# Softmax weights of the first attention written into 12 blocks of 128 columns, with 12 transposes a batch

### Which function is being tuned?

```python
def _L0_xattn_ref(q, k, v, Wq, bq, Wk, bk, Wv, bv, Wo, bo):
    N_HEAD, D_MODEL, D_K, D_V, D_O = (16, 128, 64, 64, 128)
    b, n_q, _ = q.shape                                  # 32, 128
    qh = (q @ Wq + bq).reshape(b, -1, N_HEAD, D_K)
    kh = (k @ Wk + bk).reshape(b, -1, N_HEAD, D_K)       # 77 rows
    vh = (v @ Wv + bv).reshape(b, -1, N_HEAD, D_V)
    scores = jnp.einsum('bqhd,bkhd->bhqk', qh, kh) / scale
    attn = jax.nn.softmax(scores, axis=-1)
    out = jnp.einsum('bhqk,bkhd->bqhd', attn, vh).reshape(b, n_q, N_HEAD * D_V)
    return out @ Wo + bo

x = x + _L0_xattn_ref(_layernorm(x), ctx_1024, ctx_1024, ...)
x = x + _L0_ffn_ref(_layernorm(x), ...)
x = x + _L1_xattn_ref(_layernorm(x), ctx_1024, ctx_1024, mask_SxS2_ik0, ...)
x = x + _L1_ffn_ref(_layernorm(x), ...)
```

### What does the change do?

GpSimd no longer scales `sc` in place. It writes into a new tile `packed` of 12 blocks of 128 columns: columns 0 to 76 of block h hold head h (0 to 11); columns 96 to 127 hold a piece of 32 keys of one of the heads 12 to 15, three pieces to a head, so that the third reaches past the 77 keys into a zeroed border of 32 columns behind `sc`. Columns 77 to 95 are set to zero once. The pieces are written by an operation of their own ahead of the two halves, which are now of six heads. TensorE transposes 12 blocks of 128 columns, in three groups of four. ScalarE copies each group twice: 77 rows into `pT` as before, and rows 96 and on into the rows of the fourth part of `pT` that the piece belongs to. The waits follow: the counts of the transposes (three a batch), of the copies (six a batch), and GpSimd's wait for the last transposes of the batch before, since `packed` exists once. Value product (0, 1), which writes the bank of the last group, waits for both of its copies.

```diff
--- before.py
+++ after.py
@@ -36,6 +36,7 @@
 SF = 512
 GROUP = 4
 HALF_HEADS = NH // 2
+WHOLE = 12
 EPS = 1e-5
 SMALL_LOADS = 10
 TURN = 8
@@ -178,7 +179,9 @@
         ckeys = kbd[:, :, :, :].rearrange("p s c n -> p s (c n)")
         qk_w = qT[:, :, :].rearrange("p c q -> p (c q)")
         vv = sb("vv", [SK, 2, C0 * P])
-        sc = sb("sc", [P, 2, NH * SK])
+        sc_slots = sb("sc", [P, 2, NH * SK + 32])
+        sc = sc_slots[:, :, 0:NH * SK]
+        packed = sb("packed", [P, WHOLE, P])
         smax = sb("smax", [P, 2, NH])
         ssum = sb("ssum", [P, 2, NH])
         rinv = sb("rinv", [P, 2, NH])
@@ -242,7 +245,7 @@
         xrows1 = nc.dram_tensor("xrows1", (L1.tiles * P, D), F32, kind="Internal").ap()
         yrows1 = nc.dram_tensor("yrows1", (L1.tiles * P, D), F32, kind="Internal").ap()
 
-        r_scratch = sc[:, :, :].rearrange("p s n -> p (s n)")
+        r_scratch = sc_slots[:, :, :].rearrange("p s n -> p (s n)")
         xg = r_scratch[:, 0:TURN * D].rearrange("p (t d) -> p t d", d=D)
         ysb = r_scratch[:, TURN * D:2 * TURN * D].rearrange("p (t d) -> p t d", d=D)
         xgT = qT[:, 0:2, :]
@@ -416,10 +419,16 @@
             def normalise(b, s):
 
                 pool.wait_ge(rinv_done, b + 1)
+                if b:
+                    pool.wait_ge(t_ready, 3 * b)
+                split = bass.AP(sc_slots[:, s, WHOLE * SK:].tensor, sc_slots[:, s, WHOLE * SK:].offset,
+                                [list(sc_slots[:, s, :].ap[0]), [32, 3], [SK, 4], [1, 32]])
+                nc.gpsimd.tensor_tensor(packed[:, :, 96:P].rearrange("p (c g) k -> p c g k", c=3), split,
+                                        rinv[:, s, WHOLE:NH].unsqueeze(1).unsqueeze(3).broadcast_to([P, 3, 4, 32]), ALU.mult)
                 for k in range(2):
-                    p = sc[:, s, k * HALF_HEADS * SK:(k + 1) * HALF_HEADS * SK].rearrange("p (h k) -> p h k", h=HALF_HEADS)
-                    nc.gpsimd.tensor_tensor(p, p, rinv[:, s, k * HALF_HEADS:(k + 1) * HALF_HEADS].unsqueeze(2)
-                                            .broadcast_to([P, HALF_HEADS, SK]), ALU.mult).then_inc(p_done, 1)
+                    lo, hi = k * WHOLE // 2, (k + 1) * WHOLE // 2
+                    nc.gpsimd.tensor_tensor(packed[:, lo:hi, 0:SK], sc[:, s, lo * SK:hi * SK].rearrange("p (h k) -> p h k", k=SK),
+                                            rinv[:, s, lo:hi].unsqueeze(2).broadcast_to([P, WHOLE // 2, SK]), ALU.mult).then_inc(p_done, 1)
 
             def root(turn, n, var, done):
                 pool.wait_ge(var, turn + 1)
@@ -437,6 +446,9 @@
             root(0, 2, var_ready, rstd_ready)
             pool.wait_ge(ld["ctx"], 16)
             copy_contexts(0)
+            nc.gpsimd.memset(packed[:, :, :], 0.0).then_inc(zeros_set, 1)
+            nc.gpsimd.memset(sc_slots[:, :, NH * SK:], 0.0).then_inc(zeros_set, 1)
+            pool.wait_ge(zeros_set, 3)
             normalise(0, 0)
             for i in range(PAIRS - 1):
                 g = i // 2 - 2 if i % 2 == 0 else -1
@@ -660,8 +672,10 @@
                     nc.scalar.copy(vv[:, s, n * 512:(n + 1) * 512], ps[0:SK, bank, :]).then_inc(v_done, 1)
 
             def move_pT(b, g):
-                act.wait_ge(t_ready, 4 * b + g + 1)
+                act.wait_ge(t_ready, 3 * b + g + 1)
                 nc.scalar.copy(pT[:, g, :], ps[0:SK, TB + g % 2, :]).then_inc(pt_done, 1)
+                n = min(32, SK - 32 * g)
+                nc.scalar.copy(pT[32 * g:32 * g + n, 3, :], ps[96:96 + n, TB + g % 2, :]).then_inc(pt_done, 1)
 
             def move_oT(b, half):
                 act.wait_ge(ot_ready, 2 * b + half + 1)
@@ -679,7 +693,6 @@
                 move_pT(b0, 1)
                 move_pT(b0, 2)
                 move_oT(b0, 0)
-                move_pT(b0, 3)
                 move_oT(b0, 1)
                 move_xT(i + 1, inputs=not last, results=not first)
                 exponentials(b1, 1)
@@ -691,7 +704,6 @@
                     move_v(b0 + 2, 0, (0,))
                 move_pT(b1, 2)
                 move_oT(b1, 0)
-                move_pT(b1, 3)
                 if not last:
                     exponentials(b0 + 2, 0)
                 move_oT(b1, 1)
@@ -976,7 +988,7 @@
             def subtract_max(b, s):
                 dve.wait_ge(s_ready, b + 1)
                 if not (isinstance(b, int) and b < 2):
-                    dve.wait_ge(t_ready, 4 * b - 4)
+                    dve.wait_ge(p_done, 2 * b - 2)
                 lo = ps[:, 0:2, 0:6 * SK].rearrange("p a (h k) -> p a h k", h=6)
                 hi = ps[:, 2, 0:4 * SK].rearrange("p (h k) -> p h k", h=4)
                 nc.vector.tensor_reduce(smax[:, s, 0:12].rearrange("p (a h) -> p a h", a=2), lo, AX_X, ALU.max)
@@ -1133,7 +1145,7 @@
             dve.wait_ge(L0.rank_ready, 1)
             positions()
             places(PAIRS // 2 - 1)
-            dve.wait_ge(t_ready, 4 * NB)
+            dve.wait_ge(p_done, 2 * NB)
             tile_tables()
             result_weights()
 
@@ -1453,17 +1465,16 @@
                     mm.then_inc(s_ready, 1)
 
             def transpose_probs(b, s, g):
-                if g % 2 == 0:
-                    pe.wait_ge(p_done, 2 * b + g // 2 + 1)
-                if g >= 2:
-                    pe.wait_ge(pt_done, 4 * b + g - 1)
+                if g < 2:
+                    pe.wait_ge(p_done, 2 * b + g + 1)
+                else:
+                    pe.wait_ge(pt_done, 6 * b + 2)
                 for k in range(4):
-                    h = 4 * g + k
-                    mm = nc.tensor.transpose(ps[0:SK, TB + g % 2, k * P:(k + 1) * P], sc[:, s, h * SK:(h + 1) * SK], ident[:, :])
+                    mm = nc.tensor.transpose(ps[:, TB + g % 2, k * P:(k + 1) * P], packed[:, 4 * g + k, :], ident[:, :])
                 mm.then_inc(t_ready, 1)
 
             def weigh_values(b, s, g):
-                pe.wait_ge(pt_done, 4 * b + g + 1)
+                pe.wait_ge(pt_done, 6 * b + (2 * g + 1 if g < 3 else 6))
                 for k in range(4):
                     h = 4 * g + k
                     lo = 64 * (h % 2)
@@ -1483,7 +1494,6 @@
                 weigh_values(b, s, 0)
                 transpose_probs(b, s, 2)
                 weigh_values(b, s, 1)
-                transpose_probs(b, s, 3)
 
             def attend_end(b, s):
                 weigh_values(b, s, 2)
@@ -1529,7 +1539,7 @@
                 turn_rows(i + 1, inputs=not last, results=not first)
                 project(b0, (wo_done, b0) if not first else (bias_added, 1))
                 if not last:
-                    keys(i + 1, [None, None, (pt_done, 4 * b0 + 3), (wo_done, b0 + 1), (k_done, 3 * i + 4), (k_done_act, 3 * i + 4)])
+                    keys(i + 1, [None, None, (pt_done, 6 * b0 + 6), (wo_done, b0 + 1), (k_done, 3 * i + 4), (k_done_act, 3 * i + 4)])
                 if not first:
                     router_logits(i - 1, i + 1, place)
                 if not last:
@@ -1545,10 +1555,10 @@
                     pe.wait_ge(k_done_act, 3 * i + 6)
                 attend_middle(b1, 1)
                 if not last:
-                    value_half(0, 1, (pt_done, 4 * b1 + 3))
+                    value_half(0, 1, (pt_done, 6 * b1 + 6))
                 attend_end(b1, 1)
                 if not last:
-                    value_half(1, 0, (pt_done, 4 * b1 + 4))
+                    value_half(1, 0, (pt_done, 6 * b1 + 4))
                     value_half(1, 1, (ot_done, 2 * b1 + 1))
                 else:
                     project(b1, (wo_done, b1))
```

### What does the profiler show before the change?

How to read it: one execution, slowest core, us unless ns; L and a number is a source line. 1 busy time by engine, 2 the same in 40 slices (tenths; PEclk the granted TensorE clock), 3 DMA queues, 4 the chain that set the end, 5 groups by cost and what they waited for, 6 DMA issues and landing times.

```text
span 1107.3 us, 25056 instructions
## 1 busy us (share of the span) xinstructions
PE 997.0 (90%) x7952; PEld 764.7 (69%) x7952; DVE 621.9 (56%) x1398; ACT 515.6 (47%) x1073; POOL 569.5 (51%) x705
## 2 busy tenths in 40 slices
PE   6899999999999997199999995799999998897993
PEld 5677777777777776099999994456666665465862
DVE  4557676767576764322222222899999985742223
ACT  2555555555555553044444442356666665322630
POOL 0222253334435253545555555788888753375656
PEclk9999999999999998599999997699999999998997
DMA  9711122221112121311111111011111101012524
GB/s 321 261 46 46 46 64 65 67 77 54 54 54 62 47 65 56 103 38 48 47 47 47 47 41 39 24 35 48 47 47 42 39 25 44 13 51 71 145 63 122
DMA packets 99328, 73.61 MB, mean 66 GB/s; under 512 B 8464, under 2 KB 92688, under 8 KB 99024
## 3 DMA queue, kind: packets, MB, share of 16 engines
q1 hardware_dynamic: 93136, 60.39, 17.9%
q0 software_dynamic: 6144, 12.60, 4.1%
HBM read 30.49 MB, written 38.27 MB: 62 GB/s over the span
## 4 chain that ended last, share of the span: by engine, by line
PE 69%; DVE 11%; POOL 8%; issue 5%; ACT 4%; DMA 2%; DVEq 1%; SPq 0%; POOLq 0%; ACTq 0%
PE ps L1630 14%; PE ps L1643 7%; PE ps L1434 6%; PE ps L1715 5%; PE ps L1451 5%; PE ps L1462 5%; PE ps L1471 4%; PE ps L1497 4%; PE ps L1439 3%; POOL xrows L467 3%; PE ps L1721 3%; POOL ew L629 3%; PE ps L1703 2%; ACT pT L765 2%; PE ps L1622 1%
## 5 line engine op out<-in xcount | busy, mean ns | idle before, releaser
L421 POOL TENSOR_TENSOR sc<-sc,rinv 128x616 f32<-128x616 f32 x64 | 76.5, 1216 | 222.6 <-DVE rinv L996 222.6
L1224 DVE TENSOR_TENSOR kbd<-ps,qT 128x512 f32<-128x512 f32 (+1 forms) x96 | 60.0, 625 | 209.0 <-PE ps L1630 202.4
L1630 PE MATMUL ps<-qT,rows_all 128*128 128x128 f32 x1344 | 171.8, 280 | 2.3 <-ACT qT L724 1.7
L1630 PEld LDWEIGHTS ps<-qT,rows_all 128*128 128x128 f32 x1344 | 161.1, 195 | 7.6 <-ACT qT L724 6.5
L479 POOL COPY rows_all<-ew 128x1024 f32 (+1 forms) x120 | 93.0, 786 | 111.1 <-PE ps L1630 105.1
L664 ACT COPY pT<-ps 77x512 f32<-77x512 f32 x128 | 71.4, 582 | 116.6 <-PE ps L1462 116.6
L1643 PE MATMUL ps<-rows_all,kbd 128*128 128x128 f32 x672 | 91.3, 276 | 0.1
L765 ACT COPY pT<-ps 77x512 f32<-77x512 f32 x128 | 71.0, 578 | 42.8 <-PE ps L1715 41.9
L531 POOL TENSOR_TENSOR sc<-sc,rinv 128x616 f32<-128x616 f32 x64 | 76.9, 1222 | 24.7 <-DVE rinv L1292 24.6
L1471 PEld LDWEIGHTS ps<-pT,vv 77*64 77x64 f32 x1024 | 54.2, 137 | 47.6 <-issue 25.3
L1643 PEld LDWEIGHTS ps<-rows_all,kbd 128*128 128x128 f32 x672 | 83.0, 193 | 0.5 <-DVE kbd L1224 0.3
(11 more groups left out here) (211 smaller groups left out, 1935.1 us busy)
## 6 DMA issues: line engine op xcount, KB each, us to landing
yrows<-zeros SPq DMA_DIRECT2D x16, 1088.0 KB, 5.6
ew<-in_ew SPq DMA_DIRECT2D x1, 6144.0 KB, 19.2
sc<-xrows SPq DMA_DIRECT2D x72, 64.0 KB, 1.8
yrows<-sc SPq DMA_DIRECT2D x72, 64.0 KB, 1.5
rows_all<-xf SPq DMA_DIRECT2D x32, 128.0 KB
ew<-in_late SPq DMA_DIRECT2D x15, 256.0 KB, 3.0
xrows<-zeros SPq DMA_DIRECT2D x1, 3072.0 KB, 16.1
sc<-xrows SPq DMA_DIRECT2D x12, 256.0 KB, 2.8
```

The source lines that it names most:

```text
L421: nc.gpsimd.tensor_tensor(p, p, rinv[:, s, k * HALF_HEADS:(k + 1) * HALF_HEADS].unsqueeze(2) .broadcast_to([P, HALF_HEADS, SK]), ALU.mult) ...
L1630: mm = nc.tensor.matmul(ps[:, bank, o:o + P], step_in[:, s, at:at + P], xgT[:, s, k * P:(k + 1) * P], start=True, stop=True)
```

### What were the times without the change?

| | before |
|---|---|
| median of three runs | 1113.3 us |
| profiled execution, own time | 1109.19 us |
| span of the profile | 1107.3 us |
| granted TensorE clock, whole span | 0.958 |
| TensorE matmul busy | 997.0 us (90%) |
| ScalarE busy | 515.6 us (47%) |
| GpSimd busy | 569.5 us (51%) |
| VectorE busy | 621.9 us (56%) |
| stretch from 200 to 300 us, in the first attention: TensorE / ScalarE / GpSimd busy | 99.36 / 55.23 / 38.31 us |
| granted clock in that stretch | 1.00 |

### What was predicted before the run?

TensorE was taken to bound the first attention unless a wait replaced its work; 0.6 us saved a pair against ScalarE and GpSimd delays netted likeliest +0.15 us a pair, +2.5 us in all: 1116 us, range 1104 to 1128.

### What happened to the run time?

Slower: a run takes 1.5% more time than it did.

The changed kernel took 1129.33 us (median of four runs, 1124.05 to 1138.85) beside 1114.67 us of the kernel before (median of four runs). The ratio is 1.0147 with a 95% interval of 1.0079 to 1.0214: slower by about 1.5%, just outside the range that was given.

What follows compares the result with a forecast made beforehand.

Steps and rivals of the forecast that it cites:

- what bounds, and where the gain would go: First attention: TensorE bounds it; the group that left becomes a ScalarE wait at value product (0, 1), exponentials 0.2 us later.
- the gain on TensorE: First attention's transposes: last group removed saves 0.59 us a batch, wider ones give back 0.3; 9 us in 16 pairs.
- ScalarE's term: Second batch of a pair: seven copies, 7 x 0.53 = 3.7 us, end at 283.3; value product (0, 1) started at 283.20.
- the smaller terms: GpSimd's packing: end 0.15 us later, behind exponentials 0.2 later; second half lands at 289.5, transposes due at 289.2 wait.
- GpSimd's end: GpSimd's scaling and packing before the transposes: end moves from 2.39 to about 2.54 us, by elements moved.
- The sum: Per pair of batches in the first attention: between -0.3 and +0.6 us, likeliest +0.15, or +2.5 us in all.
- The strongest way to faster: First attention: wide transposes cost no more, waits fit TensorE's work; 19 us off, 1094 us; faster by over 1%: 0.18.

### Why was the prediction wrong?

The prediction was 1116 us, within 1% as the likeliest outcome, in a range of 1104 to 1128 us; the kernel takes 1129.33 us beside 1114.67, ratio 1.0147 (1.0079 to 1.0214).

**The main cause.** The kernel became slower because ScalarE must copy every group of transposes a second time, to bring the rows from 96 on to their place, and TensorE waits for that. With these copies left out, and all else as in the change, the kernel took 1110.87 us, 0.37% less than before (interval 0.13 to 0.6%), and the pair of batches 25.04 us instead of 26.08 (25.47 before). So the copies cost 1.04 us a pair, more than the four transposes a batch that were saved, which gave about 0.4 us a batch. They act in two ways at once. In the second batch of a pair, value product (0, 1) (the next pair's values) writes the bank of the last group and waits 1.12 us until ScalarE has made seven copies: two of each group and one of a value product. And behind the same copies stand the exponentials of the next batch, 0.45 us later than before (14.23 against 13.78 us from the projection), whose sums and GpSimd's weights then hold the next batch's transposes. Shortening the first way alone, with the value product's copy moved behind the others (the wait fell from 1.12 to 0.69 us), gave a pair of 26.12 us, no gain, and 1126.91 us; taking the exponentials 0.5 us earlier on ScalarE alone gave 0.27 us a pair, 1125.43 us; both together gave 0.70 us a pair and 1116.45 us, the time of the kernel before within its interval.

**Right: what bounds, and where the gain would go.** The prediction said that TensorE bounds the stage unless a wait takes its place, and that the saved group turns into a wait for ScalarE at value product (0, 1), with the exponentials later and the second group of transposes waiting for GpSimd. The wait, the later exponentials and the held transposes are all in the trace.

**Right by two errors: the gain on TensorE.** It was put at 0.59 us a batch less 0.3 us because transposes of 128 columns would take longer. They did not: eight took 0.87 us with 77 columns and with 128. But leaving out a group of four did not give 0.59 either: in the first batch of a pair, from the second product with the values to the third, 1.30 us passed instead of 1.70. The two score products between them took 0.72 us instead of 0.52 and kept the other 0.2. The prediction's own figures hinted at it: eight transposes took 0.87 us, so four are worth 0.44, and the rest of the 0.59 goes with the change between products of the values and others, which stays; that reading is argued from these times and no run parts it. About 0.40 us a batch is saved; that 0.3 was predicted is luck. The Trainium skill, "TensorE: Matmul & The Clock Gate", section "LDWEIGHTS (loading the stationary operand)", says that loading the weights takes time by their columns; the records of the loads are on average 0.149 us with 77 columns and 0.143 us with 128, and the time of the group shows no difference, so a sum by that rule would have been wrong here.

**Wrong: the size of ScalarE's term.** This is the step that failed. Seven copies were put at 7 x 0.53 = 3.7 us, from two whole copies that took 1.06 us; they took 4.08 us (290.67 to 294.75). A whole copy starts 0.48 us after another whole copy, but 0.60 us after or before a second copy. With the second copies read from row 0 instead of 96, only the one that also writes to row 0 came down to 0.48 us. So the value product started 0.52 us later than the time on the chain that the prediction went by (0.68 by the records of the timeline), not 0.1, and the exponentials 0.45 us later, not 0.2. As an estimate, 0.38 us less on ScalarE would have left 0.23 of the measured 0.61 us a pair, close to the 0.15 that was predicted. The Trainium skill, "ScalarE: Activation LUTs", section "What ACT_TABLE_LOAD costs", says of ACTIVATE instructions that they overlap by about 93 ns back to back. The copies of like start rows do the same here (0.58 us each, 0.48 us apart); the trace shows no overlap for the others. "VectorE: DVE Perf Modes" of the Trainium skill, section "Two Vector instructions with no wait between them", gives as a model that a VectorE instruction waits for the end of those before it when its input or output starts in another group of 32 rows than the last one in the same memory. It says so of VectorE alone; ScalarE's copies here behave alike (0.60 us apart at 0.58 us each).

**Wrong: the smaller terms.** GpSimd's end was put at 2.54 us after its start, by elements; it came at 2.69 us (0.84 for the pieces, 1.85 for the two halves). Leaving the pieces out gave 0.27 us a pair and 1121.61 us. The start of the stage was not in the sum: the first projection came 2.6 us later (42.41 for 39.84 us), 1.5 of it at a lower granted clock (0.60 from 34 to 38 us) behind a wait of 3.00 us for GpSimd.

**The sum.** Per pair, +0.15 us was predicted between -0.3 and +0.6; +0.61 was measured, so about 9 us in 15 pairs instead of 2. With the 2.6 us at the start and a dip of the clock of 3 us (below), these make most of the 16.2 us that lie ahead of the first experts in the profile. The 6.7 us behind them are not explained by the change; the granted clock of the whole span differs from run to run (0.934 to 0.955). Of the 14.7 us between the medians, the pairs and the start, as the profile shows them, make some 12; the cause of the rest stays open.

**The strongest way to faster** had the waits fit into TensorE's own work, 19 us less. Without the second copies, and so with most waits gone, the kernel is 0.37% faster than before, some 4 us: even that side was too high. A group is worth about 0.40 us, and in each pair GpSimd takes back 0.26: without the second copies the eight transposes of the first batch took 1.13 us on the chain instead of 0.87, the second four being held for GpSimd.

### What carries over to other kernels?

Before work is taken from the bounding engine and given to one that is half idle, follow the receiving engine's queue in order through one period: what stands behind the new work there (here a bank's release and the next batch's exponentials) counts, not the engine's busy share (55% for ScalarE here). Where two chains run side by side with little slack, an edit to one can show little or nothing (0.27 us less and 0.04 us more a pair here, 0.70 less together); move both before judging either. And price a copy by the distance from start to start in the very order in which it will run, since the distance changed with the rows of its neighbours.

### What did the runs show of the hardware?

Transposes of 128 columns cost what those of 77 cost here: 0.87 us for eight. A ScalarE copy of 13, 32 or 77 rows of 512 elements took 0.58 us each; from start to start it was 0.48 us between copies of the same start rows and about 0.60 us where they changed.

TensorE's granted clock: in the profile of the changed kernel one pair, 225.41 to 254.94 us, took 29.53 us instead of 26.5. The windows of that stretch (us; busy us and instructions of PE, PEld, DVE, ACT, POOL; granted clock; DMA share; GB/s):

```profile
230.00:240.00 10.00, 8.88 (x59) 5.93 (x57) 5.59 (x14) 6.13 (x13) 2.67 (x3) 0.98 0.01 2
240.00:250.00 10.00, 10.00 (x48) 6.15 (x48) 3.13 (x10) 4.35 (x8) 2.67 (x3) 0.68 0.00 0
```

The value product at 239.20 us took 1.60 us instead of 1.08, the first slow one. Ahead of the fall TensorE had waited 1.12 us for ScalarE, as in every other pair, where the clock stayed. A mean of 0.68 means that most of the 10 us from 240 to 250 ran at the lower of the two levels, 1.2 instead of 2.4 GHz, and "busy 10.00" there is slow work, not more work. No other profile of this study shows a fall between 60 and 390 us, so it is not part of the 0.61 us a pair. From 30 to 60 us the kernel before has 1.00 and all changed kernels 0.94 to 0.96; in the changed one TensorE waited 3.00 us for GpSimd there, where it was 2.39 us before; without GpSimd's pieces it waited 2.20 us and the clock was 0.96, so the length of this wait alone does not settle it.
